# AdaLN block, head of the feed-forward: both halves of the first tile pair, then both halves of the second

**Trace summary.** The page is one execution under the profiler, slowest core; times in us unless marked ns, Lnnn a source line. Parts: engine busy times, 40 slices in busy tenths (PEclk is TensorE's granted clock), DMA queues, the critical chain, the costliest instruction groups (busy, mean ns, idle before and its releaser), DMA issues.

```text
span 700.0 us, 10307 instructions
## 1 busy us (share of the span) xinstructions
PE 674.0 (96%) x3352; PEld 553.0 (79%) x3352; DVE 499.4 (71%) x923; ACT 297.8 (43%) x669; POOL 239.2 (34%) x204
## 2 busy tenths in 40 slices
PE   6979898999999999999999999999999999999998
PEld 4657686788878888888878888788878888788776
DVE  5699889786695867686695967867685966943633
ACT  3625474343732455333732437334542437233132
POOL 3214234242442415333352414433252323423131
PEclk8899999999999999999999999999999999999999
DMA  7204322011000110001100200001100100010000
GB/s 255 92 23 124 117 72 88 5 58 64 31 1 30 60 48 12 0 30 60 60 0 17 73 30 30 0 30 60 60 0 0 44 15 0 0 60 1 0 1 31
DMA packets 11332, 29.44 MB, mean 42 GB/s; under 512 B 1296, under 2 KB 1296, under 8 KB 11312
## 3 DMA queue, kind: packets, MB, share of 16 engines
q1 hardware_dynamic: 11312, 29.18, 12.3%
HBM read 24.92 MB, written 4.26 MB: 42 GB/s over the span
## 4 chain that ended last, share of the span: by engine, by line
PE 82%; DVE 13%; issue 2%; ACT 2%; DMA 1%; POOL 1%; SPq 0%; DVEq 0%; POOLq 0%; ACTq 0%
PE bank L990 15%; PE bank L992 15%; PE bank L991 15%; PE bank L1065 8%; PE bank L1067 8%; PE bank L1066 8%; PE bank L1107 3%; PE bank L1109 3%; PE bank L1108 3%; PE bank L1081 3%; DVE w_lo L637 2%; DVE act L644 2%; DVE act L647 2%; DVE den L760 1%; PE bank L1094 1%
## 5 line engine op out<-in xcount | busy, mean ns | idle before, releaser
L360 POOL TENSOR_TENSOR a_lo<-act,a_hi 128x512 fp32r<-128x512 f32 x119 | 159.4, 1342 | 264.9 <-ACT a_hi L457 264.9
L644 DVE SCALAR_TENSOR_TENSOR act<-act,bank 128x512 f32<-128x512 f32 x128 | 86.9, 679 | 110.3 <-ACT act L463 110.3
L457 ACT ACTIVATE a_hi<-act 128x512 fp32r<-128x512 f32 x128 | 80.8, 631 | 174.2 <-DVE act L647 174.2
L463 ACT ACTIVATE act<-bank 128x512 f32<-128x512 f32 x128 | 75.7, 591 | 106.7 <-PE bank L992 99.5
L990 PE MATMUL bank<-hT_hi,w_hi 128*128 128x512 f32 (+1 forms) x320 | 113.6, 355 | 4.8 <-DVE act L647 4.7
L991 PE MATMUL bank<-hT_lo,w_hi 128*128 128x512 f32 (+1 forms) x320 | 111.6, 349 | 0.0
L992 PE MATMUL bank<-hT_hi,w_lo 128*128 128x512 f32 (+1 forms) x320 | 111.4, 348 | 0.0
L990 PE MATMUL bank<-yT_hi,w_hi 128*128 128x512 f32 (+1 forms) x292 | 107.6, 368 | 1.7 <-DVE act L647 1.6
L992 PE MATMUL bank<-yT_hi,w_lo 128*128 128x512 f32 (+1 forms) x292 | 107.0, 366 | 0.0
L991 PE MATMUL bank<-yT_lo,w_hi 128*128 128x512 f32 (+1 forms) x292 | 107.0, 366 | 0.0
L1065 PE MATMUL bank<-a_hi,w_hi 128*128 128x512 f32 x256 | 103.7, 405 | 2.6 <-DVE a_lo L652 1.6
(11 more groups left out here) (103 smaller groups left out, 1017.2 us busy)
## 6 DMA issues: line engine op xcount, KB each, us to landing
rows<-mod_rows SPq DMA_DIRECT2D x15, 512.0 KB, 3.8
stage<-weights SPq DMA_DIRECT2D x27, 256.0 KB, 2.7
x_sb<-x SPq DMA_DIRECT2D x8, 512.0 KB, 4.7
base<-xT SPq DMA_DIRECT2D x8, 512.0 KB, 3.4
outT<-x1T SPq DMA_DIRECT2D x7, 512.0 KB, 2.6
base<-wmod SPq DMA_DIRECT2D x1, 512.0 KB, 3.7
act<-wmod SPq DMA_DIRECT2D x1, 512.0 KB, 6.6
x1T<-wmod SPq DMA_DIRECT2D x1, 512.0 KB, 8.1
```

The lines of the kernel that those rows point to most:

```text
L360: pool.tensor_tensor(a_lo[:, k % NAB, :], act[:, k % NACT, :], a_hi[:, k % NAB, :].bitcast(F32), ALU.subtract).then_inc(alo_ready, 1)
L457: se.activation(a_hi[:, k % NAB, :], act[:, k % NACT, :], ACT.Copy).then_inc(ahi_ready, 1)
L463: se.activation(act[:, k % NACT, :], gt_ps[k % 2][:, :], ACT.Tanh, scale=0.25 if k % PAIRS < HT else 0.5).then_inc(th_ready, 1)
L644: ve.scalar_tensor_tensor(out=a, in0=a, scalar=1.0, in1=gt_ps[k % 2][:, :], op0=ALU.add, op1=ALU.mult).then_inc(tg_done, 1)
```

**Old kernel.**

| | before |
|---|---|
| median of three runs | 701.24 us (701.08 to 701.75) |
| profiled execution, its own time | 701.66 us |
| its span | 700.0 us |
| PE busy | 674.0 us, 96% of the span |
| DVE busy | 499.4 us, 71% |
| ACT busy | 297.8 us, 43% |
| POOL busy | 239.2 us, 34% |
| chain that ended last | PE 82%, DVE 13%, issue 2%, ACT 2%, DMA 1%, POOL 1% |
| mean granted TensorE clock | 0.989 of full speed |

**Task.**

```python
# x (16, 256, 256); all float32; mod = (silu(c) @ wmod) split into sa, ca, ga, sb, cb, gb
h = _layernorm(x, axis=-1) * (1 + ca) + sa
x = x + ga * _L0_attn_ref(h, w_qkv, w_swiglu, w_out)   # rms norm, qkv, cumulative sums, gated hidden layer
h = _layernorm(x, axis=-1) * (1 + cb) + sb
x = x + gb * _L0_ffn_ref(h, w_gate, w_up, w_down)

def _L0_ffn_ref(x, w_gate, w_up, w_down):               # 256 -> 1024 -> 256
    gate = jnp.einsum('bsd,hd->bsh', x, w_gate)
    up = jnp.einsum('bsd,hd->bsh', x, w_up)
    gated = jax.nn.silu(gate) * up
    return jnp.einsum('bsh,dh->bsd', gated, w_down)
```

**Modification.** The second halves of the two tile pairs move into the loop over the pairs. Before, the order of the four parts was (pair 0, half 0), (pair 1, half 0), (pair 0, half 1), (pair 1, half 1); after, it is (pair 0, half 0), (pair 0, half 1), (pair 1, half 0), (pair 1, half 1). It holds for all eight blocks. No other engine's program is changed.

```diff
                     G_half(i, j, 0)
                     if j == 0 and not more:
                         N(i, 1)
-                G_half(i, 0, 1)
-                G_half(i, 1, 1)
+                    G_half(i, j, 1)
```

**Effect.** The kernel needs nearly the same time, 0.15% more.

| | before | after |
|---|---|---|
| median of 20 runs each | 701.37 us (700.21 to 702.11) | 702.38 us (701.09 to 704.86) |
| ratio after/before | | 1.0015, 95% interval 1.0009 to 1.0021 |
| profiled execution, its own time | 701.66 us | 701.09 us |
| its span | 700.0 us | 699.4 us |
| first block: first to second start of line 785 | 84.44 to 169.83: 85.39 us | 82.98 to 168.25: 85.27 us |

The change costs 1.0 us, a third of what was forecast; at 0.15% it lies within 0.2% of the time before, an outcome that the forecast gave a chance of 0.10. The profiled execution of the changed kernel has a shorter span because its first 83 us, which the change does not touch, ran 1.46 us shorter there; from the first block's line 785 on it is longer: -0.12 + 0.60 + 0.41 = +0.89 us.

A forecast was written before the change was run, and what follows sets the result against it. TensorE, 96% busy, bounds the kernel, so only waits change: 2.3 us over six middle blocks, +0.3 in the first and +0.5 in the last give +3.1 us, 704.2 us when rounded down, between 702.6 and 705.3.

The forecast's parts named there:

- The stop: At the second half's matmuls, TensorE would wait for hT_lo: 0.72 us lost plus about 0.08 refill per middle block.
- The wait of pair 2 that goes away: Pair 2's wait for a_ready of pair 0, 0.42 us per middle block, would go as pair 0 ends one part earlier.
- Net +0.38 us per block: In each of six middle blocks, added waits less those taken away leave +0.38 us, 2.3 us over six.
- The first block: The first of the eight blocks, with the same order, was put at +0.3 us.
- The last block: hT_lo comes at 664.29 whatever the order; pair 2 would start at 668.72 against 668.21, +0.5 us.
- The other side: Pair 0's earlier product starts VectorE and ScalarE sooner, outweighing the hT_lo stop: 700.4 us; chance 0.03 faster, 0.10 within 0.2%.

**Why the prediction was wrong in size and right in direction.**

**Main cause.** The kernel is 1.0 us slower (ratio 1.0015, 1.0009 to 1.0021) because TensorE, which bounds it, now stands still in each block until VectorE has finished the low part of the second half's transposed input. (A block is 512 tokens in two halves; there are eight, and the six middle blocks are those between the first and the last. A pair is one of the eight tile pairs of the hidden layer.) In a middle block that costs 0.79 us, 0.71 of standing and 0.08 of refill. With the same order but the stop removed, by letting the second half of the first tile pair read the first half's columns, the kernel took 696.08 us against 701.18 for the old one. So the order gives back 0.7 us per block by ending two short waits with their refills, and the net is +0.10 us in each of six middle blocks, +0.41 in the last and -0.12 in the first: +0.89 us in the traces, +1.0 in the medians.

**The stop: right.** The prediction put it at 0.72 us plus 0.08 for the refill, from the end of the low part and a release time of 0.15 us read in the last block. Measured 0.71 and 0.08, with a release of 0.14 us. In the second block the old order hid the low part behind one part of the first half, from 181.68 to 183.07 us; the second half began there, when the low part, ended at 182.25, had been ready for 0.82 us.

**The wait of pair 2 that goes away: right in kind, too small.** It was put at 0.42 us. That was the standing, but pair 2's second matmul also came 0.34 us after its first instead of 0.23, and that refill of 0.11 us went with the wait. The prediction charged a refill to the new stop and credited none to the old one. Over six blocks that is 0.7 us.

**"Net +0.38 us per block": this is the step that failed.** The measured net is 0.10. The sum took from the list of waits that TensorE waits for little but VectorE's product, once per block, and so put every other wait at nothing. Of the difference of 0.28, 0.11 is the refill above and 0.16 a third wait that the prediction did not look for, ten microseconds further on. There the cumulative-sum matmuls of the second half stood on GpSimd's low part of their operand, which in the second block was ready at 196.60 us for a reader that could have started at 196.67 and started at 196.74. The first pair's product now comes 1.02 us ahead of pair 2 instead of just in time, the chain behind it on ScalarE and GpSimd moves up with it, and that operand is ready 0.75 us ahead. It is not the stop that makes this room: with the stop removed the operand still came 0.59 us ahead. Moving these matmuls behind the down projection in the old order gained 1.26 us (699.92 against 701.18 us); in the new order the same move changed the middle blocks by 0.02 us. So the term is 0.16 us per block, 1.0 us over six. The forecast of +3.1 us less this 1.0, less 0.7 for the refill, less 0.4 in the first block and 0.1 in the last is the +0.9 of the traces; it put the likeliest time at 704.2 us and the low end at 702.6, and 702.4 was measured. That the direction held is in part luck: the missed 0.28 us was three quarters of the 0.38, and the sign in a middle block hangs on the 0.10 that is left.

**The first block: wrong sign.** It was put at +0.3 and measured -0.12. The prediction took it for a block like the others. But there VectorE also makes low parts of weights between the products (2.04 us just ahead of the product of pair 1), and pair 3 waits long for the product of pair 1 in both orders: TensorE loses 1.72 us at that place before and 1.35 after. From the block's first output product to the start of pair 3 it is 21.87 us before and 21.77 after, so most of what the new order loses ahead of that wait is taken out of it. With the stop removed it is 21.76, so here the stop costs nothing that is not already waited for. That VectorE's chain sets this start is read from the traces; it was not tried alone.

**The last block: right.** +0.5 was forecast, and +0.41 measured; the 0.1 between them is again the refill behind the wait of pair 2. With the old order in that block alone, its length went back to 42.38 us from 42.78.

**The other side, an earlier chain behind pair 0 that pays for the stop: it was named with the wrong link.** It was tied to ScalarE serving the high part of the second half 0.5 us sooner, at a time of 700.4 us; that time is within 0.2% of the one before, an outcome given 0.10 in all, and the measured time fell into it too, from the slower side. ScalarE served the high part of the second half no sooner: 1.11 us after the start of its transposes in both traces. But the earlier product did shorten another wait behind it, and the forecast should have taken that mechanism into the likeliest case.

**What to carry to other kernels.**

When a stop is moved on the engine that bounds a kernel, follow every product that is now earlier or later to its next reader, and on to the end of the period; a standstill of 0.07 us with its refill, once per block, was worth 1.0 us over this kernel. Read small waits between starts of instructions, since modelled ends of matmuls hide them from the list of waits, and count a refill on both sides of the sum. A part that runs first in order to free a buffer pays only if the operand of the next part is there by then: here it came 0.57 us, plus the 0.15 us of release, too late.

**What the runs showed of the hardware.**

- A stop of TensorE costs more than its standing: the matmul after the first one came 0.20 us behind it instead of 0.12 (256 columns), and 0.30 to 0.34 instead of 0.23 (512 columns), even behind a standstill of only 0.07 us.
- From the end of VectorE's low part of the second half's input (hT_lo) to the start of the matmul that waited for it passed 0.14 us (180.68 to 180.82) and 0.15 us (663.32 to 663.47), and 0.14 us from the end of GpSimd's ww_lo (196.60 to 196.74), but from the end of VectorE's product for pair 0 to the first matmul of pair 2 only 0.05 us (186.72 to 186.77 before). Why these differ was not tried.
- Matmuls in a stream start 0.117 us apart at 256 columns and 0.233 at 512, at a granted clock of 1.00, the 2.4 GHz level. The Trainium skill, "TensorE: Matmul & The Clock Gate", section "Back-to-back issue gap", gives N/2.4 + 2.5 ns for an isolated warm matmul, which comes to 216 ns at 512 columns, and about 131 ns per matmul of 512 columns for a sustained stream in which each has its own weight load. This trace, such a stream, agrees with neither: the measured 233 ns decides.
- A standstill of 1.5 us in the last block did not lower the granted clock. Windows of TensorE after the change (stretch, length, busy, clock, DMA share, GB/s):

```profile
659.00:662.00 3.00, 2.97 (x21) 1.00 0.00 0
662.00:664.00 2.00, 0.53 (x4) 1.00 0.00 0
664.00:668.00 4.00, 4.00 (x36) 1.00 0.02 4
```

- In the first 20 us the granted clock differs between executions: 0.62 in the stretch 10 to 20 us of the kernel before, 0.69 in that of the changed one. The start that was 1.46 us shorter goes with a higher mean clock: the profiled execution of the changed kernel had 0.993 and reached its first line 785 at 82.98 us, the five other profiled ones had 0.989 or 0.990 and reached it at 84.14 to 84.57. Of the 20 executions of the changed kernel, six had 0.993 and a median of 701.3 us, fourteen 0.990 and 702.5; of the 27 of the kernel before that the experiments are compared with, three had 0.993 or more and 700.4 us, twenty-four 0.990 or less and 701.2. So the change costs 0.9 us in one group and 1.3 in the other. What decides the clock at the start stays open.
